# Cross-attention of a decoder layer: VectorE's loop over batches written out

## The diff under test

VectorE's loop over the 15 batches becomes 15 copies of its body. The batch number is then a Python integer and not a register, so every wait of VectorE is for a constant. Two conditions that told the first batch (number -1) by its type now tell it by its value. TensorE, ScalarE, GpSimd and the DMA queue keep their loops.

```diff
             def input_normalised(b):
...
-                    if not isinstance(b, int):
+                    if b >= 0:
                         dve.wait_ge(keys_split.sem, keys_split.at(b - 1, n + 1))
...
             def take_part(b, n):
 
                 f = KQ[n]
-                if not (isinstance(b, int) and n < WHOLES):
+                if not (b < 0 and n < WHOLES):
                     dve.wait_ge(low_ready.sem, low_ready.at(b, n + 1 - WHOLES))
...
             dve.wait_ge(weights_split, N_WEIGHTS + 1)
             probabilities_of(0, 0)
-            with dve.Fori(0, B - 1) as b:
+            for b in range(B - 1):
                 one_pass(b, steps, True)
             one_pass(B - 1, last, False)
```

## What the kernel has to compute

```python
x = _layernorm(x + _L0_attn_ref(x, ...))                          # self-attention
x = _layernorm(x + _L0_xattn_ref(ctx_1024, x, mask_BxS2_bk0, ...))  # cross-attention
x = _layernorm(x + _L0_ffn_ref(x, ...))                           # 8 experts, 2 for each token
...
# _L0_xattn_ref: x is (16, 256, 256); 16 heads of 64; keys are 256 of the context and 256 of the tokens
xn = layer_norm(x, g1, b1)
ln_lat = layer_norm(latents, g2, b2)
q = ln_lat @ Wq
kv = jnp.concatenate([xn, ln_lat], axis=1) @ Wkv
k, v = jnp.split(kv, 2, axis=-1)
q, k, v = (to_heads(q), to_heads(k), to_heads(v))
weight = jnp.einsum('bhld,bhnd->bhln', q * scale, k * scale)
weight = jnp.where(full_mask[:, None, None, :], weight, neg)
weight = jax.nn.softmax(weight, axis=-1)
out = jnp.einsum('bhln,bhnd->bhld', weight, v)
out = out.transpose(0, 2, 1, 3).reshape(b, l, heads * dim_head)
return out @ Wout
```

## The kernel as it stood

| | before |
|---|---|
| device time, median of 3 | 2531.53 us (2530.78 to 2532.49) |
| profiled execution | 2529.97 us, span 2528.2 us |
| TensorE busy, share of the span | 2289.9 us, 91% |
| VectorE busy | 1860.8 us, 74% |
| ScalarE busy | 1712.1 us, 68% |
| GpSimd busy | 1063.2 us, 42% |
| from 1100 to 1350 us, inside the loop: TensorE, VectorE, ScalarE busy | 244.49, 177.55, 172.63 of 250 us |

### Profiler output for the unedited kernel

One profiled execution on the slowest core, in us unless ns is written; L12 is line 12 of the kernel. 1 busy time (PEld: TensorE's weight loads), 2 busy tenths in 40 slices (PEclk: granted clock), 3 DMA queues, 4 the chain that ended last, 5 costly groups with the idle time before them and its releaser, 6 DMA issues. The chain is left out here.

```text
span 2528.2 us, 62593 instructions
## 1 busy us (share of the span) xinstructions
PE 2289.9 (91%) x18072; PEld 1962.0 (78%) x18072; DVE 1860.8 (74%) x5340; ACT 1712.1 (68%) x4375; POOL 1063.2 (42%) x1098
## 2 busy tenths in 40 slices
PE   6899999995999999999999999999996399999990
PEld 5787787774777877788778877887785399999990
DVE  6888888884776677667766776667764387878866
ACT  5788888883766676667666766676664376766752
POOL 4454555536333443344344434343332234444424
PEclk9999999997999999999999999999998699999995
DMA  7565555551000000000000000000000477777766
GB/s 200 136 137 132 128 132 133 130 125 39 18 18 9 9 17 18 17 2 17 18 18 1 17 17 18 9 9 17 18 9 5 150 236 232 235 243 226 240 207 208
DMA packets 161045, 224.40 MB, mean 89 GB/s; under 512 B 33920, under 2 KB 127744, under 8 KB 160640
## 3 DMA queue, kind: packets, MB, share of 16 engines
q1 hardware_dynamic: 151008, 202.42, 28.8%
q0 software_dynamic: 9664, 20.53, 2.4%
q10 hardware_dynamic: 224, 0.00, 0.0%
HBM read 140.15 MB, written 24.01 MB: 65 GB/s over the span
## 5 line engine op out<-in xcount | busy, mean ns | idle before, releaser
L1350 POOL TENSOR_TENSOR x_ox_lo<-x_ox,x_ox_hi 128x256 fp32r<-128x256 f32 x129 | 127.3, 987 | 518.4 <-ACT x_ox_hi L1461 518.4
L1453 ACT COPY x_pt<-x_work 128x512 f32<-128x512 f32 x512 | 263.0, 603 | 93.8 <-PE x_work L1925 93.7
L501 ACT ACTIVATE prob<-prob,low 128x128 f32<-128x128 f32 (+1 forms) x512 | 229.2, 451 | 55.5 <-DVE low L728 55.4
L1941 PE MATMUL x_av<-x_pt,x_vx 128*64 128x256 f32 x2064 | 252.8, 387 | 1.9 <-ACT x_pt L1453 1.9
L1447 ACT ACTIVATE wox<-wox,x_low 128x512 f32<-128x512 f32 x256 | 182.2, 713 | 72.1 <-DVE x_low L1651 72.1
L1343 POOL TENSOR_TENSOR x_k_lo<-x_whole,x_k_hi 128x512 fp32r<-128x512 f32 x128 | 164.3, 1284 | 140.7 <-ACT x_k_hi L1494 135.0
L1631 DVE COPY x_whole<-x_proj 128x512 f32<-128x512 f32 x192 | 132.5, 690 | 119.2 <-PE x_proj L1840 118.0
L1941 PEld LDWEIGHTS x_av<-x_pt,x_vx 128*64 128x64 f32 x2064 | 138.2, 137 | 104.0 <-issue 49.3
L2310 ACT ACTIVATE h_t<-h_bank,b_s 128x256 f32<-128x256 f32 x312 | 131.0, 471 | 105.7 <-PE h_bank L2502 96.7
L2502 PE MATMUL h_bank<-xg_hi,w_hi 128*128 128x256 f32 x624 | 177.8, 285 | 23.7 <-DVE xg_lo L2375 22.3
L2261 POOL DMA_INDIRECT expert_rows<-y_s,tokens x78 | 99.0, 1269 | 233.5 <-DVE y_s L2410 215.5
(11 more groups left out here) (310 smaller groups left out, 8151.4 us busy)
## 6 DMA issues: line engine op xcount, KB each, us to landing
w_s<-w SPq DMA_DIRECT2D x156, 512.0 KB, 4.8
k_parts<-k_hi SPq DMA_DIRECT2D x128, 128.0 KB, 2.4
q_parts<-q_hi SPq DMA_DIRECT2D x128, 128.0 KB, 2.4
k_parts<-pos_parts SPq DMA_DIRECT2D x128, 64.0 KB, 2.4
k_parts<-k_lo SPq DMA_DIRECT2D x64, 128.0 KB, 2.4
q_parts<-q_lo SPq DMA_DIRECT2D x64, 128.0 KB, 2.4
w_s<-expert_rows SPq DMA_DIRECT2D x16, 512.0 KB, 4.9
b_s<-b SPq DMA_DIRECT2D x39, 128.0 KB, 2.9
```

Of the source, the lines that this page charges most:

```text
L501: ins = nc.scalar.activation(s, s, ACT.Exp, bias=low[:, u, c:c + 1], scale=-1.0, accum_out=den[:, u, c:c + 1])
L1350: pool.tensor_tensor(ox_lo[:, m % 2, :], ox[:, m % 2, :], ox_hi[:, m % 2, :].bitcast(F32), ALU.subtract).then_inc(ox_ready.sem, 1)
L1453: nc.scalar.copy(pt[:, PT_AT + u % QUAD, :], work[u % QUAD][:, :]).then_inc(pt_taken.sem, 1)
L1941: ins = matmul(av[DH_X * o:DH_X * (o + 1), 0:S], vx[:, n, DH_X * h:DH_X * (h + 1)], pt[:, u:u + 3:2, n * P:(n + 1) * P], start=(n == 0), s ...
```

## Forecast, written ahead of the run

TensorE was taken to set the time, its three waits of 25 us over 14 turns bounding the gain; 15.4 us from the first and third plus 4.8 us from half the second made 20 us, giving 2511 us, range 2503 to 2525 us.

## On the chip

Change in run time: -1.4%.

The kernel with VectorE's program written out takes 2495.73 us (2494.0 to 2496.13, 4 runs) against 2531.16 us for the kernel before on the same chip: a ratio of 0.9858 (95% interval 0.9841 to 0.9875), 35.4 us less.

A forecast was written before the change was run, and what follows sets the result against it.

The forecast's parts named there:

- VectorE pays for the turn, and that all three waits hang on it: Cross-attention loop: VectorE stands 2.70 and 0.82 us a pass; low, x2 and ScalarE's x2 copy wait through direct delay or backlog.
- a faster VectorE wins back no more than the idle time shown before TensorE's three waits: Cross-attention passes: TensorE's waits before matmuls, 1.78 us a pass, 25 us over 14 turns, cap the gain.
- half of TensorE's wait for ScalarE's copy of x2 stays: Second wait, at L1840: only half, 4.8 us, expected gone because ScalarE's own turn remains.
- The forecast of 20 us: Expected gain in the cross-attention loop: first and third waits gone, 15.4 us, plus half the second, 4.8 us.
- The strongest way to a slower kernel: Long VectorE program stalls 0.82 us in each of 8 units, 6.6 us a pass, giving 2554 us; slower: chance 0.06.

## Afterwards

### Why the prediction was wrong: the right mechanism, sized by idle time that the profile shows too small

The measured outcome is 35.4 us less, 2495.73 us; the prediction was 2511 us with a range of 2503 to 2525 us.

**The main cause.** Where VectorE's loop jumped back, it stood for about 2.7 us and then, two masked scores on, for another 0.8 us. The backlog from this made TensorE, which sets the pace of cross-attention, wait three times a pass. Written out, there is no jump, and from 770 to 1855 us, inside the passes, TensorE has no wait left; between the first and the last store of x2 34.6 us are gone. What shows it: with the loop kept but three batches to a turn, so 4 turns and not 14, each of the three waits came 4 times and the kernel took 2503.36 us; with everything written out and VectorE held for the turn's length by extra statistics (the held kernel, further down), all three waits came back and the kernel took 2524.85 us, 3.6 us below the kernel before. With 3 us of the same extra work put 1.4 us ahead of the pass's first scores, where VectorE had waited for TensorE, it took 2493.29 us and nothing came back.

**That VectorE pays for the turn, and that all three waits hang on it: right.** The view of the loop's own line in the kernel before, over one turn (duration in ns as least/median/most, then first and last start in us), shows the jump itself:

```profile
L1757 DVEq COMPARE_BRANCH  x1: 68/68/68, 882.4 to 882.4; - x1
L1757 DVEq FUSED_REGOPS  x1: 63/63/63, 885.2 to 885.2; - x1
```

The branch takes 68 ns, and the next instruction of VectorE's sequencer starts 2.8 us later. That fits the Trainium skill's page "Runtime: NRT & Kernel Launch", section "Instruction fetch mechanics", which says that instructions are fetched ahead in order, and that a taken branch to a page that is not at hand makes the engine stop until that page has been fetched. The trace agrees as far as it goes: a gap behind the branch in every turn, none in the copies written out. It also shows packets of the instruction queue there (packets, MB, share). The lines are of the whole kernel before, of the whole kernel after, and of 882 to 884 us in the kernel before:

```profile
q14 instruction: 121, 0.99, 0.1%
```

```profile
q14 instruction: 79, 0.65, 0.1%
```

```profile
q14 instruction: 1, 0.01, 1.1%
```

The difference is 42, as many as three for each of 14 turns. In the four turns from 717 to 965 us one packet lies 0.8 to 1.2 us behind the branch, inside the gap, a second 3.2 to 3.6 us behind it, ahead of the second standing, and a third 5.6 to 6.0 us behind it. That VectorE stands because it waits for these packets is still inferred from their place, as no run moves them alone.

**That a faster VectorE wins back no more than the idle time shown before TensorE's three waits, 14 x 1.78 = 25 us: wrong, and the step that failed.** The waits are the right three, but this term of the sum was too small: between the stores of x2 34.6 us went, 2.47 us for each of 14 turns. The idle time shown for the waits is less than what they cost. TensorE's timeline in the kernel before, around them:

```profile
887.88 1.04 PE L1925 MATMUL x_work<-ident,wox 128*128 128x128 f32 x8
889.18 1.09 PE L1925 MATMUL x_work<-ident,wox 128*128 128x128 f32 x8 [0.27 <-DVE x_low L1651]
890.03 0.48 PE L1840 MATMUL x_proj<-x_wkv_hi,x_keys_hi 128*128 128x512 f32 x1
...
905.55 0.28 PE L1877 MATMUL x_out_sum<-x_wox_hi,x_ox_lo 128*128 128x256 f32 x1
...
908.45 1.91 PE L1925 MATMUL x_work<-ident,wox 128*128 128x128 f32 x16
911.05 0.39 PE L1840 MATMUL x_proj<-x_keys_hi,x_wkv_hi 128*128 128x256 f32 x1 [0.69 <-ACT x_x_t L1465]
```

and the same matmuls in the kernel after:

```profile
882.89 1.91 PE L1925 MATMUL x_work<-ident,wox 128*128 128x128 f32 x16
884.56 0.48 PE L1840 MATMUL x_proj<-x_wkv_hi,x_keys_hi 128*128 128x512 f32 x1
...
900.04 0.28 PE L1877 MATMUL x_out_sum<-x_wox_hi,x_ox_lo 128*128 128x256 f32 x1
900.16 0.60 PE L1824 MATMUL x_proj<-ident,x_x 128*128 128x128 f32 x4
...
902.04 1.91 PE L1925 MATMUL x_work<-ident,wox 128*128 128x128 f32 x16
903.70 0.36 PE L1840 MATMUL x_proj<-x_keys_hi,x_wkv_hi 128*128 128x256 f32 x1
```

Read from start to start, and not as idle time:

| wait in this pass | start to start before | after | cost | idle shown |
|---|---|---|---|---|
| transposes of unit 0 to the next projection | 890.03 - 887.88 = 2.15 | 884.56 - 882.89 = 1.67 | 0.48 | 0.27 |
| last output product to the transposes of x2 | 906.56 - 905.55 = 1.01 | 900.16 - 900.04 = 0.12 | 0.89 | 0.73 |
| transposes of unit 2 to the next projection | 911.05 - 908.45 = 2.60 | 903.70 - 902.04 = 1.66 | 0.94 | 0.69 |
| sum | | | 2.31 | 1.69 |

A matmul of 256 columns stands in the trace for 0.28 us, but the next one starts 0.12 us after it when nothing holds it. So the idle time ahead of x2's transposes begins to count 0.16 us after the engine could have gone on; ahead of the two other waits, behind the 128-column transposes, it is short by 0.21 and 0.25 us. The Trainium skill's page "Perfetto Trace Analysis", section "Tensor Engine Instruction (MATMUL, LD_WEIGHTS)", says that the profiler does not observe the end of a matmul but estimates it from the instruction's size and a delay. The trace agrees: the records overlap, 0.28 us long and 0.12 us apart. The sum of 2.31 us is nearly all of the 2.41 us by which most passes differ (82.40 against 79.99 us from one pass's transposes of x2 to the next's).

**That half of TensorE's wait for ScalarE's copy of x2 stays, because ScalarE's own turn may come to light: wrong.** It went whole. ScalarE's first exponentials of the pass in the kernel after:

```profile
879.12 0.72 ACT L1447 ACTIVATE x_more_probs<-x_more_probs,x_low 128x512 f32<-128x512 f32 x1 [2.52 <-DVE x_low L1651]
```

They start right behind VectorE's first masked scores (878.38 + 0.69 us), and what ended ScalarE's idle time was VectorE, so its own turn cost nothing that can be seen. The forecast of 20 us fell 15 us short: the half held back was 4.8 us of that, and the idle time shown too small another 34.6 - 25 = 9.6 us.

**The strongest way to a slower kernel, a long program brought in with stalls of its own: did not come.** From 640 to 1900 us, in the written-out copies, VectorE has no idle time that ends in nothing shown.

**Waits for constants in place of counted ones, the change's other half: worth about 3 us.** The 645 register operations of 40 ns that the loop's counted waits needed are gone. With three batches to a turn, all of them counted, the passes without a turn left TensorE no wait and took 79.99 us, as with all written out, so by itself the counting costs nothing there. Behind a turn it adds a little. Between the stores of x2 the held kernel stayed 3.2 us short of the kernel before, 0.2 us a pass, and these lie on VectorE between the statistics of the inputs and the next unit's scores: 895.36 - 891.03 = 4.33 us in the kernel before, 894.22 - 890.09 = 4.13 us in the held one. The same stretch of the first pass, ahead of which no loop has turned, takes 4.32 us with either loop, and 4.12 and 4.13 us in the kernel after and in the held one. So the 0.2 us come with the loop's body, where the waits are counted, and not with its turn. In the passes without a turn VectorE has time for them: with three batches to a turn it waits 0.7 to 1.1 us for TensorE in this stretch. That the register operations are what takes the 0.2 us was not tested by a run of its own.

### What to carry to other kernels

Look behind a loop's branch for standing that nothing releases, and follow its backlog to the engine that sets the pace: 3.5 us on an engine that is busy 71% of the time cost 2.4 us of nearly every pass, because they lay right in front of work that TensorE needed next, while 3 us of work that ended 1.4 us earlier were free. Three batches to a turn brought 26.0 us of the 35.4 with three copies of the body in place of fifteen. What a wait of TensorE costs is read from the starts of its matmuls against the same pair without the wait; here the idle time shown was a lower bound, 1.69 us for 2.31 us in one pass, and not an upper one.

### What was not expected of the hardware

TensorE runs its own loop over the same 15 batches with over 600 matmuls a pass, and in the kernel after it shows no standing at its turns: it is busy for 250.00 of the 250 us from 1100 to 1350 us, with three turns in them. TensorE's sequencer takes its next instruction of the loop's own line 0.3 us after the start of the branch (1114.1 to 1114.4 us, 1274.1 to 1274.4 us), where VectorE's took 2.8 us. The turn that cost VectorE 2.8 us behind its branch cost TensorE nothing that can be seen.
